# Cross-attention and a top-2 expert layer on one core: statistics and weight pieces moved, a 14-tile early gate, one-hots from 32 small operations

## The chip, the cores and the metric

The kernel runs on one core of a Trainium2 chip. Its five engines are TensorE (PE, whose weight loads are shown as PEld), VectorE (DVE), ScalarE (ACT), GpSimd (POOL) and SyncE (SP, which here only issues transfers). The metric is the device time of one execution in microseconds (us). Each engine has an instruction stream of its own, and the streams meet only at semaphores.

## The reference, cut to what matters

```python
x = x + xattn(layernorm(x), ctx, ctx, abundance, ...)   # x (2, 1024, 256); 16 heads of 16; 64 keys a batch row
x = x + ffn(layernorm(x), gate_w, expert_bias, w1, w2, w3)

def ffn(xf):                                    # 2048 tokens, 8 experts, hidden 704
    scores = softmax(xf @ gate_w.T)
    sel = top_k(scores + expert_bias, 2)        # two experts for each token
    for e in range(8):                          # over the tokens of expert e, times their score
        h = silu(xe @ w1[e]) * (xe @ w3[e])
        out = out + h @ w2[e] * m
    return scatter_add(out, token_idx)
```

## The kernel before, in words

The 2048 tokens are 16 tiles of 128 (`T`). The program has three parts.

**Attention, 20 steps.** Every engine runs a hand-written function `step(t)` for t from 0 to 19, and tiles pass through it shifted against each other: step t makes the scores of tile t, the probabilities of t-1, the attention output of t-2, the second layer norm of t-3 and the gate's logits of t-4, and prepares the queries of tiles t+3 and t+4. Within an engine the order is exactly that of the code, so an instruction that waits holds everything behind it. Names: `x_transpose` (PE, L1165) brings a normalized tile across, `tokens_high` and `tokens_low` (ACT L651, DVE L855) evict it as a high f16 half and the rest, `queries` (PE L1183 to L1185) multiply, `queries_high` and `queries_low` (ACT L659, DVE L862) evict. `top` (DVE L965) is the maximum of the scores, L984 subtracts it, ACT L734 takes the exponential, `probs_over` (PE L1342) transposes the probabilities in two halves and `probs_across` (ACT L770) evicts each half, counting `pt_sb`. PE L1286 makes `o` and L1313 brings it across, DVE L974 and L978 normalize it (`o_inv`, `o_sb`). The transposes of the second norm's rows, the x2T (PE L1270, evicted by ACT L728), write into the PSUM tensor `ptps` that the probabilities use as well, and wait until both halves of the tile before are evicted.

The first layer norm's statistics come in four groups of tiles (`LN_GROUPS`, L192): 0–1, 2–3, 4–7, 8–15. DVE makes them (`first_stats` L825, `first_moments` L830), POOL makes the scales from them (`first_scales`, L471 to L477) and applies them from tile 4 on (`rows_apply`, L524); ACT applies them to tiles 0 to 3. Three instructions that split the output bias in two (L1005 to L1008, the bo chain) stand behind the last group.

**Weights.** The expert weights are loaded in 32 pieces of 1408 or 768 columns, and each is split in two: ACT writes the high f16 half (`piece_high`, L632), then POOL the low one (`piece_low`, L515). The tables `plan` and `late` (L267, L268) give the step of each piece. SP's load of a piece waits for both halves of the piece that had its buffer before. The four late pieces lie where the probabilities were, and so wait for their last use.

**Gate and routing.** The gate (softmax, ranks) is computed for the first `EARLY` tiles while the last steps run and for the others after them: `gate_shift` (L925), `gate_scores` (L933), `beaten`, `ranks` (L951). From the ranks DVE works out a slot for every choice of a token, 39 tiles of 128 slots. A matmul of one-hot matrices (PE L1370, 32 pairs) turns that into the list of tokens by slot. `oneh_b` marks the place within a tile (32 times 128 columns, L1073), `oneh_a` the tile (32 times 39, L1076), and `val_a` is `oneh_a` times the token's number (L1078).

**Experts.** From about 194 us on, 39 tiles are gathered by an indirect transfer (POOL L574, after a copy of the tile's indices, L571), multiplied and added to the output. The change touches nothing here but the first gathers.

## Time and profile before

| | |
|---|---|
| time, median of 3 runs | 438.52 us (437.52 to 440.04) |
| the profiled execution | 439.58 us, its span 437.8 us |
| mean granted TensorE clock | 0.892 of full speed |
| busy PE, DVE, ACT, POOL | 354.1, 240.5, 197.6, 237.0 us |
| chain that ended last, by engine | PE 68%, DVE 10%, DMA 6%, ACT 6%, issue 4%, POOL 1% |

The busy times are averages over parts with different limits: the experts take the half after 194 us with PE almost full, the attention steps run from about 45 to 155 us, and the gate and the routing in between leave PE nearly idle. The rows below are in order of time; an idle time in brackets is that of the engine just before the instruction, with what ended it. Where a row has xN, its time is that of N instructions in a row.

### The profile page before, as it was taken

To read this page: it belongs to the slowest core of one execution; us is meant where nothing else is said; L and a number is where in the kernel's file an instruction comes from. 1 tells how busy PE (TensorE), PEld (TensorE's weight loads), DVE (VectorE), ACT (ScalarE), POOL (GpSimd) and SP (SyncE) were. 2 spreads that over 40 slices of the span, in tenths; PEclk is the share of its full clock that TensorE was granted. 3 is DMA by queue.
4 is the path that set the end of the run, shared out by engine and by line. 5 is a ranking of instruction groups with operands and counts; after the bars stand their busy time and mean duration, and the time that the engine had idled before them with its cause. 6 is when DMAs were issued, how large, how long until landed. Compare 5 with 4: busy or idle time off the path is not lost.

```text
span 437.8 us, 9846 instructions
## 1 busy us (share of the span) xinstructions
PE 354.1 (81%) x2573; PEld 266.7 (61%) x2574; DVE 240.5 (55%) x615; ACT 197.6 (45%) x343; POOL 237.0 (54%) x295
## 2 busy tenths in 40 slices
PE   2676699999888862128899999999999999999830
PEld 1455578888876752115567776767677767776620
DVE  1655776576665247925555555555555555555400
ACT  3567477787877632004333334333344444333300
POOL 6319786675775755041345565655555555664340
PEclk9886898898999655558999999999999999999995
DMA  7923676767895721023777777777777777889546
GB/s 235 317 26 96 187 213 162 198 184 162 241 214 167 238 60 20 0 73 64 122 125 135 136 138 136 135 134 135 133 134 134 135 138 130 133 136 143 95 57 204
DMA packets 121523, 61.53 MB, mean 141 GB/s; under 512 B 97170, under 2 KB 116124, under 8 KB 121468
## 3 DMA queue, kind: packets, MB, share of 16 engines
q1 hardware_dynamic: 113408, 50.45, 49.0%
q0 software_dynamic: 7488, 10.39, 15.6%
q10 hardware_dynamic: 604, 0.41, 0.4%
q8 instruction: 12, 0.20, 0.2%
q14 instruction: 11, 0.09, 0.1%
HBM read 28.88 MB, written 11.60 MB: 92 GB/s over the span
## 4 chain that ended last, share of the span: by engine, by line
PE 68%; DVE 10%; DMA 6%; ACT 6%; issue 4%; POOL 1%; SPq 0%; POOLq 0%; ACTq 0%; DVEq 0%
PE sc L1389 11%; PE sc L1390 10%; PE sc L1391 10%; PE bank L1286 6%; PE bank L1405 5%; PE bank L1408 5%; PE bank L1407 4%; PE bank L1328 3%; PE ptps L1342 3%; ACT w_lo L770 2%; DMA acc<-xn,put_now 2%; DMA arena<-x 2%; PE bank L1299 2%; PE ptps L1270 1%; DMA arena<-arena 1%
## 5 line engine op out<-in xcount | busy, mean ns | idle before, releaser
L1389 PE MATMUL sc<-w_hi,arena 128*128 x312 | 99.1, 318 | 11.8 <-DMA arena<-x 9.9
L605 POOL DMA_INDIRECT acc<-xn,put_now x39 | 62.5, 1601 | 74.4 <-DVE xn L1139 63.4
L1390 PE MATMUL sc<-w_hi,arena 128*128 x312 | 98.8, 317 | 0.0
L1391 PE MATMUL sc<-w_lo,arena 128*128 x312 | 98.7, 316 | 0.0
L797 ACT ACTIVATE arena<-sc,slot_score 128x352 f32<-128x352 f32 x78 | 43.2, 553 | 117.2 <-PE sc L1391 116.1
L1126 DVE SCALAR_TENSOR_TENSOR arena<-sc,slot_score,arena 128x352 f32<-128x352 f32 x78 | 45.5, 584 | 86.0 <-ACT arena L797 84.8
L515 POOL TENSOR_TENSOR w_lo<-stage_w,w_hi 128x1408 f16<-128x1408 f32 (+1 forms) x32 | 72.5, 2275 | 23.9 <-ACT w_hi L632 20.8
L1405 PE MATMUL bank<-w_hi,arena 128*128 x234 | 63.8, 273 | 3.8 <-DMA arena<-arena 2.0
L1408 PE MATMUL bank<-w_lo,arena 128*128 x234 | 61.7, 273 | 0.0
L574 POOL DMA_INDIRECT arena<-table,get_now x39 | 41.3, 1060 | 31.2 <-POOL get_now L571 31.2
L1407 PE MATMUL bank<-w_hi,arena 128*128 x195 | 53.2, 273 | 0.0
L1389 PEld LDWEIGHTS sc<-w_hi,arena 128*128 128x128 f16 x312 | 30.8, 99 | 34.8 <-issue 19.5
L1133 DVE TENSOR_TENSOR arena<-arena 128x64 f16<-128x64 f32 (+2 forms) x117 | 40.1, 398 | 10.1 <-ACT arena L804 9.6
L1391 PEld LDWEIGHTS sc<-w_lo,arena 128*128 128x128 f16 x312 | 30.9, 99 | 16.7
L571 POOL COPY get_now<-arena 128x1 int32 (+1 forms) x39 | 26.8, 688 | 26.1 <-DVE arena L1091 16.2
L1390 PEld LDWEIGHTS sc<-w_hi,arena 128*128 128x128 f16 x312 | 30.9, 99 | 14.5
L804 ACT ACTIVATE arena<-arena 128x704 f16<-128x704 f32 x39 | 30.8, 790 | 18.0 <-DVE arena L1126 18.0
L632 ACT ACTIVATE w_hi<-stage_w 128x1408 f16<-128x1408 f32 (+1 forms) x32 | 35.2, 1103 | 0.2
L1286 PE MATMUL bank<-v_blk,w_lo 128*128 128x34 f32 x256 | 32.2, 283 | 0.2 <-ACT w_lo L770 0.2
L1286 PEld LDWEIGHTS bank<-v_blk,w_lo 128*128 128x128 f32 x256 | 31.8, 202 | 0.8 <-ACT w_lo L770 0.7
L1405 PEld LDWEIGHTS bank<-w_hi,arena 128*128 128x128 f16 x234 | 22.9, 98 | 8.9 <-issue 4.7
L784 ACT ACTIVATE x<-arena 128x256 f16<-128x256 f32 x39 | 15.9, 407 | 22.7 <-DMA arena<-table,get_now 22.7
(187 smaller groups left out, 580.5 us busy)
## 6 DMA issues: line engine op xcount, KB each, us to landing
stage_w<-in_L_ffn_w SPq DMA_DIRECT2D x16, 704.0 KB, 4.7
stage_w<-in_L_ffn_w SPq DMA_DIRECT2D x8, 384.0 KB, 4.6
stage_w<-in_L_ffn_w SPq DMA_DIRECT2D x8, 256.0 KB, 2.6
acc<-arena SPq DMA_DIRECT2D x16, 128.0 KB, 1.8
table<-xn SPq DMA_DIRECT2D x16, 128.0 KB, 2.1
arena<-in_x SPq DMA_DIRECT2D x2, 768.0 KB, 8.2
stage_w<-in_L_ffn_w SPq DMA_DIRECT2D x16, 64.0 KB, 2.5
arena<-arena SPq DMA_TRANSPOSE x53, 5.2
```

The costliest lines, as they stand in the source:

```text
L515: pool.tensor_tensor(w_lo[:, cols], staged[:, :], w_hi[:, cols], ALU.subtract).then_inc(s["wlo"], 1)
L574: pool.indirect_dma_start(out=gx[par], out_offset=None, in_=table[:, :], in_offset=bass.IndirectOffsetOnAxis(ap=get_now[par][:, 0:1], axis ...
L605: pool.indirect_dma_start(out=acc[:, :], out_offset=bass.IndirectOffsetOnAxis(ap=put_now[par][:, 0:1], axis=0), in_=y_sb[par], in_offset=N ...
L797: act.activation(sil[par].rearrange("p (c n) -> p c n", c=2)[:, c, :], h1_ps[:, c, :], ACT.Silu, scale=slot_score[par][:, 0:1]).then_inc(s ...
L1126: dve.scalar_tensor_tensor(out=sil[par][:, cc], in0=h3_ps[:, c, :], scalar=slot_score[par][:, 0:1], in1=sil[par][:, cc], op0=ALU.mult, op1 ...
L1286: ins = pe.matmul(bk7[:, j * 2 * NOUT:(j + 1) * 2 * NOUT], probT[bt % 2][:, j * P:(j + 1) * P], v_blk[:, bt % 2, j, :], start=True, stop=True)
L1389: pe.matmul(ps[:, c, :], gT[par][:, k, :], w_hi[:, cols], start=k == 0, stop=False)
L1390: pe.matmul(ps[:, c, :], gT[par][:, KD + k, :], w_hi[:, cols], start=False, stop=False)
L1391: ins = pe.matmul(ps[:, c, :], gT[par][:, k, :], w_lo[:, cols], start=False, stop=k == KD - 1)
L1405: pe.matmul(bk7[:, 0:D], hT[par][:, c, :], w_hi[:, cols], start=c == 0, stop=False)
L1407: pe.matmul(bk7[:, 0:D], hT[par][:, KF + c, :], w_hi[:, cols], start=False, stop=False)
L1408: ins = pe.matmul(bk7[:, 0:D], hT[par][:, c, :], w_lo[:, cols], start=False, stop=c == KF - 1)
```

## The change

Line numbers below, in the rows of order, are those of each kernel; after the change most lines are some ten further down.

1. **Statistics and bias.** DVE makes group 1 before the first `tokens_low`, group 2 (tiles 4–7) before `queries_low(1)`, and group 3 (tiles 8–15) in step 0 rather than 1, with the bo chain. POOL's scales for group 3 move from step 2 to step 1. On ACT, `queries_evict(0)` goes ahead of `rows_apply(2)`, and the first weight piece into step 0's first part.
2. **Pieces.** Steps 2 and 3 take two pieces each, and the late pieces are written in steps 16 and 17 rather than 16 to 19.
3. **x2T** waits for one eviction fewer: for the first half of the tile before, not for both.
4. **Gate.** `EARLY` is 14 tiles rather than 12. In step 17 DVE writes an f16 copy of the iota row, `iota16`.
5. **One-hots.** `val_a` and its multiplication are gone, `oneh_a` is written in f16. `oneh_b` comes from 32 tensor-scalar operations of 128 columns, all f16, which compare with the offset and multiply by the token's number, both read by a pointer to one value per partition. PE waits for each of them.
6. **Gathers.** The seven gathers outside the loop read their indices where they are, without the copy.

```diff
-        val_a = take(T * TOPK * (J + 1), F16).rearrange("p (n j) -> p n j", j=J + 1)
-        EARLY = T - 4
+        EARLY = T - 2
-        plan = [[], []] + [[0], [0, 1], [0], [1, 0], [1, 1]] * 3 + [[]] * 3
-        late = [[]] * T + [[0], [0], [1], [1]]
+        plan = [[], [], [0, 1], [0, 1], [0], [1, 0], [1, 1]] + [[0], [0, 1], [0], [1, 0], [1, 1]] + [[0]] + [[0, 1]] * 3 + [[]] * 4
+        late = [[]] * T + [[0, 0], [1, 1], [], []]
...
+                for n in at_step[t]:
+                    piece_low(n)
+                if t == T:
+                    pool.wait_ge(s["o_ps"], T - 1)
+                    piece_low(LATE)
                 if t == T + 1:
                     pool.wait_ge(s["o_ps"], T)
-                for n in at_step[t]:
-                    piece_low(n)
-                if t > T:
-                    for n in late_step[t - 1]:
+                    for n in range(LATE + 1, len(PIECES)):
                         piece_low(n)
...
                 queries_high(2)
+                piece_high(at_step[0][0])
                 tokens_high(3)
...
                     queries_low(2)
                     tokens_low(3)
+                    link(dve.tensor_copy(bo16[:, :], bo_all))
+                    link(dve.scalar_tensor_tensor(out=bo_rest, in0=bo16[:, :], scalar=low_rows[:, 0:1], in1=bo_all,
+                                                  op0=ALU.mult, op1=ALU.add))
+                    dve.tensor_copy(bo16[:, :], bo_rest).then_inc(s["bo_s"], 1)
+                    for n in range(8, 12):
+                        first_stats(n)
                     queries_low(3)
-                    for n in range(*LN_GROUPS[2]):
+                    for n in range(12, T):
                         first_stats(n)
-                    first_moments(*LN_GROUPS[2])
+                    first_moments(*LN_GROUPS[3])
...
                     gate_shift(0, EARLY)
+                    dve.wait_ge(s["consts"], N_CONST)
+                    rlink(dve.tensor_copy(iota16[:, :], iota_p[:, :]))
...
+            dve.tensor_tensor(oneh_a[:, :, 0:J], iota_p[:, None, 0:J].broadcast_to([P, NP, J]),
+                              pa[:, :, None].broadcast_to([P, NP, J]), ALU.is_equal).then_inc(s["oneh_ready"], 1)
+            for n in range(NP):
+                dve.tensor_scalar(oneh_b[:, n, :], iota16[:, :], pb[:, n:n + 1], tok_id[:, n // TOPK:n // TOPK + 1],
+                                  ALU.is_equal, ALU.mult).then_inc(s["oneh_ready"], 1)
...
-                    pe.wait_ge(s["pt_sb"], 2 * min(t - 1, T))
+                    pe.wait_ge(s["pt_sb"], 2 * min(t - 1, T) - 1)
...
-                if n % T == 0:
-                    pe.wait_ge(s["oneh_ready"], 2 + n // T)
+                pe.wait_ge(s["oneh_ready"], 2 + n)
...
+                if dyn:
+                    pool.tensor_copy(get_now[par][:, :], idx_get[:, col]).then_inc(s["get_idx"], 1)
+                    pool.wait_ge(s["get_idx"], j - 5)
+                    carry(pool)
+                    rows = get_now[par][:, 0:1]
+                else:
+                    rows = idx_get[:, col]
```

DVE in steps 0 and 1, before, from the statistics that follow `queries_low(3)` up to the instruction ahead of the third `top`:

```order
L825 BN_STATS w_lo<-arena 128x6 x4
L830 BN_AGGR mv_all<-w_lo 128x2 x4
L965 TENSOR_REDUCE top<-sc 128x16
L855 TENSOR_TENSOR arena<-bank,arena 128x256
L984 TENSOR_TENSOR w_hi<-sc,top 128x1024
L862 TENSOR_TENSOR arena<-bank,arena 128x8x32
L855 TENSOR_TENSOR arena<-bank,arena 128x256
L825 BN_STATS w_lo<-arena 128x6 x8
L830 BN_AGGR mv_all<-w_lo 128x2 x8
L1005 CAST bo<-w_lo 128x256
L1006 SCALAR_TENSOR_TENSOR w_lo<-bo,low_rows,w_lo 128x256
L1008 CAST bo<-w_lo 128x256
```

And after, from what follows `tokens_low(3)` up to the same place; the bo chain is L1004 to L1007, `top` is L980, the statistics are L835 and L840:

```order
L1004 CAST bo<-w_lo 128x256
L1005 SCALAR_TENSOR_TENSOR w_lo<-bo,low_rows,w_lo 128x256
L1007 CAST bo<-w_lo 128x256
L835 BN_STATS w_lo<-arena 128x6 x4
L872 TENSOR_TENSOR arena<-bank,arena 128x8x32
L835 BN_STATS w_lo<-arena 128x6 x4
L840 BN_AGGR mv_all<-w_lo 128x2 x8
L980 TENSOR_REDUCE top<-sc 128x16
L865 TENSOR_TENSOR arena<-bank,arena 128x256
L999 TENSOR_TENSOR w_hi<-sc,top 128x1024
L872 TENSOR_TENSOR arena<-bank,arena 128x8x32
L865 TENSOR_TENSOR arena<-bank,arena 128x256
```

The group of eight statistics and the bo chain, which stood ahead of the third `top`, now stand around `queries_low(3)` (L872) ahead of the second; the group of four has left this stretch.

POOL at the end of the attention steps, before, from the last step with planned pieces to the first gather (L539 to L545 are the second norm's scales, one tile each):

```order
L515 TENSOR_TENSOR w_lo<-stage_w_0,w_hi 128x1408
L539 TENSOR_SCALAR ve<-mv 128x1
L543 TENSOR_TENSOR rs<-ve,neg_half 128x1
L545 TENSOR_SCALAR nmr<-mv,rs 128x1
L515 TENSOR_TENSOR w_lo<-stage_w_1,w_hi 128x1408
L515 TENSOR_TENSOR w_lo<-stage_w_0,w_hi 128x768
L515 TENSOR_TENSOR w_lo<-stage_w_1,w_hi 128x768
L571 COPY get_now<-arena 128x1
L574 DMA arena<-table,get_now 128x264
```

And after:

```order
L515 TENSOR_TENSOR w_lo<-stage_w_0,w_hi 128x1408
L539 TENSOR_SCALAR ve<-mv 128x1
L543 TENSOR_TENSOR rs<-ve,neg_half 128x1
L545 TENSOR_SCALAR nmr<-mv,rs 128x1
L515 TENSOR_TENSOR w_lo<-stage_w_1,w_hi 128x1408
L515 TENSOR_TENSOR w_lo<-stage_w_0,w_hi 128x768
L515 TENSOR_TENSOR w_lo<-stage_w_1,w_hi 128x768
L539 TENSOR_SCALAR ve<-mv 128x1
L543 TENSOR_TENSOR rs<-ve,neg_half 128x1
L545 TENSOR_SCALAR nmr<-mv,rs 128x1
L577 DMA arena<-table,arena 128x264 x6
```

The three last pieces now stand ahead of the last tile's scales, not behind them, and the copy ahead of a gather is gone.

DVE's one-hots, before:

```order
L1076 TENSOR_TENSOR arena<-iota_p,arena 128x1248
L1078 TENSOR_TENSOR arena<-arena,tok_id 128x32x39
L1073 TENSOR_TENSOR arena<-iota_p,arena 128x2048 x2
L1085 TENSOR_TENSOR arena<-iota_p,arena 128x312
L1087 TENSOR_REDUCE arena<-arena 128x39
L1090 COPY arena<-bank 128x39
```

And after:

```order
L1081 TENSOR_TENSOR arena<-iota_p,arena 128x32x39
L1084 TENSOR_SCALAR arena<-iota,arena,tok_id 128x128 x32
L1087 TENSOR_TENSOR arena<-iota_p,arena 128x312
L1089 TENSOR_REDUCE arena<-arena 128x39
L1092 COPY arena<-bank 128x39
```

One multiplication and two large comparisons have become 32 small instructions in a row.

## Rows read from the trace of the kernel before

**Rows 1.** Chain that ended last, pieces in order of time: start us, us, engine, what

```profile
29.44 1.32 DVE w_lo L825 x4
...
39.92 2.63 DVE w_lo L825 x8
...
44.80 1.22 DVE top L965
...
72.53 2.12 PE bank L1286 x16
...
82.21 1.71 PE bank L1286 x16
...
88.90 1.71 PE bank L1286 x16
```

**Rows 2.** PE's timeline, 28 to 48: start, us, engine, line, what [idle before <-releaser]

```profile
34.00 0.69 PE L1165 MATMUL bank<-ident,xn 128*128 128x128 f32 x2 [3.61 <-POOL xn L524]
...
40.68 1.97 PE L1286 MATMUL bank<-v_blk,w_lo 128*128 128x34 f32 x16 [0.20 <-ACT w_lo L770]
```

**Rows 3.** DVE's timeline, 9 to 48 us

```profile
20.24 0.42 DVE L862 TENSOR_TENSOR arena<-bank,arena 128x256 f16<-128x256 f32 x1 [2.68 <-ACT arena L659]
...
29.01 0.42 DVE L862 TENSOR_TENSOR arena<-bank,arena 128x256 f16<-128x256 f32 x1 [2.76 <-ACT arena L659]
...
42.57 0.65 DVE L830 BATCH_NORM_AGGREGATE mv_all<-w_lo 128x2 f32<-128x6 f32 x8
43.14 0.89 DVE L1005 CAST bo<-w_lo 128x256 f16<-128x256 f32 x1
...
46.26 0.25 DVE L974 RECIPROCAL o_inv<-bank 128x16 f32<-128x16 f32 x1
```

**Rows 4.** ACT's timeline, 10 to 50 us

```profile
35.95 1.37 ACT L632 ACTIVATE w_hi<-stage_w 128x1408 f16<-128x1408 f32 x1
```

**Rows 5.** POOL's timeline, 24 to 60 us

```profile
39.42 4.46 POOL L515 TENSOR_TENSOR w_lo<-stage_w,w_hi 128x1408 f16<-128x1408 f32 x2
```

**Rows 6.** Waits, 56 to 147: engine line <- waited for: us, times, longest

```profile
PE ptps L1270 <- ACT w_lo L770: 6.3, 13, 0.9
```

**Rows 7.** Timeline of all engines, 88 to 97 us

```profile
88.25 0.41 PE L1270 MATMUL ptps<-ident,xn 128*128 128x128 f32 x2 [0.33 <-ACT w_lo L770]
...
88.70 0.38 ACT L728 ACTIVATE xn2T<-ptps 128x256 f32<-128x256 f32 x1 [0.59 <-PE ptps L1270]
```

**Rows 8.** Timeline of all engines, 135 to 210 us

```profile
159.88 0.26 DVE L925 TENSOR_TENSOR arena<-logits,arena 128x96 f32<-128x96 f32 x1
...
163.22 6.80 POOL L515 TENSOR_TENSOR w_lo<-stage_w,w_hi 128x1408 f16<-128x1408 f32 x3
...
165.21 1.68 DVE L951 TENSOR_SCALAR sel<-arena 128x96 f16<-128x96 f32 x1
...
167.23 1.25 DVE L925 TENSOR_TENSOR arena<-logits,arena 128x32 f32<-128x32 f32 x1
...
171.70 0.18 DVE L951 TENSOR_SCALAR sel<-arena 128x32 f16<-128x32 f32 x1
...
178.86 1.46 DVE L1078 TENSOR_TENSOR arena<-arena,tok_id 128x1248 f16<-128x1248 f32 x1
180.24 4.49 DVE L1073 TENSOR_TENSOR arena<-iota_p,arena 128x2048 f16<-128x2048 f32 x2
```

**Rows 9.** Groups by line and form, DVE: form xcount | busy us, mean ns | idle

```profile
L1045 DVE TENSOR_SCALAR arena<-arena 128x128 f32<-128x128 f32 x2 | 0.4, 224 | 0.0
...
L1093 DVE TENSOR_SCALAR arena<-arena,pad_row 128x39 f32<-128x39 f32 x1 | 0.2, 240 | 0.0
...
L1097 DVE TENSOR_SCALAR arena<-arena 128x39 f32<-128x39 f32 x1 | 0.2, 170 | 0.0
```

**Rows 10.** Stretches: us, busy PE PEld DVE ACT POOL, PEclk, DMA, GB/s

```profile
76.00:80.00 4.00, 4.00 (x16) 3.08 (x15) 0.96 (x2) 2.69 (x5) 1.64 (x2) 0.50 0.66 190
```

**Rows 11.** POOL's timeline, 186 to 190 us

```profile
187.39 1.25 POOL L574 DMA_INDIRECT arena<-table,get_now  x1 [0.94 <-POOL get_now L571]
```

More of the change, by code:

```diff
@@ L150, in xattn_moe @@
         iota_p = sb("iota_p", [P, P])
+        iota16 = sb("iota16", [P, P], F16)
         tok_id = sb("tok_id", [P, T])
@@ L734, in step @@
                     act.activation(prob[(t - 1) % 2], prob[(t - 1) % 2], ACT.Exp).then_inc(s["p_exp"], 1)
-                for n in at_step[t][0:1]:
+                if t > T and here(t, 3):
+                    rows2_apply(t - 3)
+                if late_step[t]:
+                    act.wait_ge(s["pt_ps"], 2 * (t - 1))
+                for n in (at_step[t] + late_step[t])[t == 0:1]:
                     piece_high(n)
+                if t == T + 1:
+                    for n in late_step[t][1:]:
+                        piece_high(n)
                 if here(t, 1):
@@ L847, in _ @@
             dve.wait_ge(s["consts"], N_CONST_MASK)
+            for tt in range(*LN_GROUPS[0]):
+                first_stats(tt)
+            first_moments(*LN_GROUPS[0])
             dve.tensor_reduce(pair_half, head_mask.rearrange("p (i r) -> p r i", r=2), AX.X, ALU.add)\
@@ L869, in spread_keys @@
                                       None, ALU.mult).then_inc(s["kb_dve"], 1)
+            for tt in range(*LN_GROUPS[1]):
+                first_stats(tt)
+            first_moments(*LN_GROUPS[1])
             tokens_low(0)
```

73 lines of the change are left out of this document (21 added, 52 removed).

## The prediction

> **What bounds the kernel now.** I read the chain that ended last first, then the timelines of the engines that it names, the waits of the attention steps, and at the end the rows of the operations that go. Three stretches bear on the change. In the first, up to about 47 us, the chain jumps between DVE and POOL [rows 1]: layer-norm statistics of later tiles, not the work of the tile at hand, are late. The reader is to see there that PE stands idle 3.61 us ahead of a transpose for POOL's normalized rows [rows 2], and that DVE reaches `o_inv` at 46.26 [rows 3] though PE's product had ended at 40.68+1.97 = 42.65 [rows 2]. In the second, the attention steps, PE is nearly full, and the wait that comes back in 13 steps is x2T's for an eviction by ACT [rows 6, 7]. In the third, from 155 to 190 us, PE is idle and DVE's gate and one-hots set the time [rows 8]. The experts behind them change nothing but their start, so what is won ahead of it counts in full.
>
> **The sum's base.** The profiled execution took 439.58 us with a span of 437.8, 1.1 us over the median of 438.52. Differences are worked out in the profiled one and taken from 438.5.
>
> **Early part: -5.3.** Two waits go. (i) The transpose at 34.00 waits for POOL's rows of tile 4, whose scales wait for the statistics of tiles 4–7 at 29.44 [rows 1, 2]. Those are now made about 10 us earlier, in an idle 2.68 us that DVE had ahead of `queries_low(1)` at 20.24 [rows 3], which hides their 1.6 (half of the eight tiles' 2.63 and 0.65). So 3.6 are gained. (ii) Between `o`'s end and `o_inv` lie 46.26-42.65 = 3.6 us, since `top(2)` at 44.80 stands behind eight statistics (2.63), their moments (0.65) and the bo chain (43.14 to 44.80, 1.7) [rows 1, 3]; this block, 4.9 us, moves ahead of `top(1)`. Together 7.2. Against it: step 0 gets 4.9 and gives up 1.6, so 3.3 more. The place to hide it is DVE's idle 2.76 ahead of `queries_low(3)` at 29.01 [rows 3], of which ACT's first weight piece, now ahead of `tokens_high(3)` and by its row 1.37 long [rows 4], takes 1.4. So 3.3-1.4 = 1.9 is pushed on, and 7.2-1.9 = 5.3. POOL's scales for tiles 8–15 are behind pieces 0 and 1 (4.46 [rows 5]) and ahead of rows wanted only at the end of step 1: nothing. The further 768-column pieces of steps 2 and 3 lie beside ACT's and POOL's idle time, and SP's two loads more stand ahead of query transfers that are wanted three steps later: nothing, while that cover lasts. Bounds: -7.2 if all is hidden; -1.5 if step 0 hides nothing (7.2-3.3) and the bo cast, now beside POOL's piece 0 as it was beside pieces 2 and 3 (0.89 us [rows 3, 5]), and the denser pieces cost some 2.4 more.
>
> **Attention steps: -4.3.** x2T waits for one eviction fewer. In the usual step PE's idle time ahead of it is 0.33 [rows 7], and there are 13 such waits with 6.3 in all [rows 6]. The second eviction is still needed, by the matmul of `o` two transposes later, and these take longer than 0.33, so this wait shouldn't come back. Next late is ACT: its idle time ahead of x2T's eviction is 0.59 [rows 7], so that it allows 0.33 and little more. I take 13 x 0.33 = 4.3. Bounds: all of the 6.3; or only -1.5, if ACT in the steps with two pieces gives most of it back.
>
> **End of the steps: -1.0.** Before, the gate collides with POOL's last pieces: the comparison at 165.21 takes 1.68 where the same line takes 0.18 at 171.70, and the subtraction at 167.23 takes 1.25 where 0.26 is usual [rows 8], both while POOL writes three pieces from 163.22 to 170.02. That is 1.5+1.0 = 2.5 us on the path. Now these pieces start as soon as the last `o` ends, ahead of the last tile's scales, and the later gate is free of them. But the early gate's subtraction (159.88) and the new cast of the iota row fall beside them, and behind that cast on DVE the last residual addition waits, then the last norm, x2T and logits. I charge it the 1.5 lost at 165.21. POOL's scales of the last tile are now queued behind the three pieces; they are wanted about when these end. So -2.5+1.5 = -1.0; bounds -2.5 (no collision) and +1.0 (cast and scales both late, 1.5+2.0-2.5). The gate's two tiles more in the early part cost nothing that a row shows.
>
> The page "SBUF — State Buffer" of the Trainium skill, section "Who interferes with whom", says that DVE and GpSimd share one pair of SBUF ports under an exclusive lock, so that the one which comes second stands still for the other's whole instruction. The rows at 165.21 and 171.70 agree. By it the bo cast and the iota cast could each wait for a whole piece of 1408 columns, 2.9 (4.46 x 1408/2176 [rows 5]), where I charge 0.6 and 1.5: 3.7 more, and the sum would be -7.3.
>
> **One-hots: +0.5.** Removed: from 178.86 to 180.24, 1.38, and the two large comparisons, 4.49 [rows 8], 5.87 in all. Added: 32 times p, the step from one small operation to the next. No row shows this form. DVE starts an instruction about 0.08 before the end of the last (178.86+1.46-180.24 [rows 8]), so p is a duration less 0.08. Over 128 columns in f32 with constants it is 0.224; with 39 columns 0.170, and 0.240 with a pointer and a second operation [rows 9]. So 89 columns cost 0.054 and a pointer 0.070. Low: 0.224 less half of the columns' 0.077 for f16, with pointers free: 0.185-0.08 = 0.106, 3.4 in all, -2.5. High: 0.240+0.054, and 0.070 for the second pointer: 0.364-0.08 = 0.284, 9.1, +3.2. Even is p = 5.87/32 = 0.183. The nearest row is that with a pointer and two operations: 0.240 and half of 0.054 for f16 columns give 0.267-0.08 = 0.187; with a little for the second pointer I take 0.20, 6.4 in all: +0.5. PE's 32 waits follow DVE, and behind the last nothing is queued but the copy of the slots, which DVE reaches only after two further operations.
>
> The page "VectorE: DVE Perf Modes" of the Trainium skill, section "The TRN2 errata", speaks against this part: an instruction on SBUF pays a fixed time, which many small tiles pay each. Its table's 58 cycles at 0.96 GHz and a quarter cycle per f16 column would be 94 ns, an estimate from the page, 3.0 us for 32, and the sum -14.4; with the 150 cycles that it measured as the fixed part it would be 190 ns and 6.1, and the sum -11.3.
>
> **Gathers: -0.9.** The first gather starts 0.94 after the copy of its index [rows 11]. This goes; the others lie beside the first tiles' wait. Bounds 0 (the same time passes after DVE's index instead) and -1.1 (with the copy).
>
> **Sum:** -5.3-4.3-1.0+0.5-0.9 = -11.0, so 438.5-11.0 = **427.5 us**.
>
> **Rivals.**
> - *A, cheap small operations.* If p is at its low end, 0.106, pointers being free and f16 columns cheap, the one-hots give -2.5 rather than +0.5: 424.5. For it: constants and pointers both reach DVE ahead of the stream. Against: the row with a pointer is 0.070 longer. Chance 0.14.
> - *B, step 0 becomes the bound.* DVE's moved block meets POOL's first piece, and `top(1)` and `tokens_low(4)` come as late as before; early part -1.5: 431.3. For it: 0.89 for a cast beside pieces [rows 3]. Against: eight statistics beside the pieces took 2.63, twice the 1.32 of four [rows 1]. Chance 0.13.
> - *C, the steps have another clock.* ACT, or the piece on POOL, sets the period, and the gain per step is a third: -1.5, 430.3. For it: ACT's slack is only 0.59. Against: PE has no other idle time there. Chance 0.10.
> - *D, slower: TensorE at its lower level for longer.* The granted clock is 0.50 (1.2 of 2.4 GHz) in 76 to 80 us, with PE busy all of the 4.00 us [rows 10]. A step that ran mostly so, from 72.53 to 82.21, took 9.7; the next, from 82.21 to 88.90, took 6.7 [rows 1]: 3.0 per step. Should five further steps fall there, +15.0 outweighs 11.0: 442.5; it decides from the fourth on (12.0). For it: PE was full in that stretch, so a denser PE is no guard. Against: PE does the same work with less idle time in it, and only one whole step was so slow here. Chance 0.06.
>
> **How the numbers follow.** The forecast as it stands, within some 3 us of 427.5, has 0.48; A 0.14, B 0.13, C 0.10, D 0.06. The remaining 0.09 is no change: B and C together with the dear one-hots, 427.5+3.8+2.8+2.7 = 436.8. About 0.5%, 2.2 us, is what a measurement of this kernel can tell from no change. Faster by more than that are the forecast, A, B and C: 0.85. Same 0.09, slower 0.06. The range is 421.0 to 434.5: below lie A with most of -7.2 and -6.3, above B and C together and some one-hots; it leaves out D, the no-change case and little more.
>
> **What the profile after would show.** Early: the 3.61 ahead of the transpose gone, `o_inv` right after `o`, at about 41. Steps: PE without idle time before x2T, 6.4 per step where the clock is full; if it is still 6.7, C. End: no comparison of the gate over 0.3 us, POOL's last piece done before the later gate begins, and the cast of the iota row near 1.5 us. One-hots: 32 operations in about 6.4 us; 3.4 says A, 9 the dear end. Gathers: the first some 0.9 earlier after DVE's index. The forecast is wrong if `top(1)` moves later than 31 us (B), or if the granted clock is 0.50 in more steps than before (D).

## The result

The changed kernel is faster by more than I forecast. A first comparison of four executions each gave 423.48 us against 438.79 (median), and a ratio of 0.9577 (95% interval 0.949 to 0.9664); a second one (e0 below) gave 423.9 and 0.9657 (0.9619 to 0.9696). Executions that fall behind the others of their kernel at a lower clock are left out of the ratios, so that two (418.37 and 422.10) stand behind the first and five behind the second. So the gain is 15 us by the larger sample and 18.5 by the first, where I had 11.0 and a range down to 421.0; the mean of the first two, 420.2, lies below the range. By the larger one the time would be 423.5 (0.9657 of 438.5), inside it.

The executions of one and the same changed kernel differ with TensorE's mean granted clock: spans of 431.5 us at 0.882, 424.1 at 0.897, 421.0 to 422.1 at 0.903, 420.3 at 0.908 and 416.6 at 0.922. That is 3.7 us for each 0.01. The rows of the changed kernel here are from e0's trace, with a span of 424.1 us at 0.897. From the page: TensorE's granted clock in 40 slices of the span, in tenths of full speed, first of the changed kernel, then of the kernel before.

```profile
PEclk9985899998997555579999999999999999999995
```

```profile
PEclk9886898898999655558999999999999999999995
```

Both have a dip in the fourth slice and the low level in the routing. From the sixth slice to the twelfth, in the attention steps, the kernel before has three slices of 8 and the changed kernel one; in the thirteenth, still in the steps, it is 9 before and 7 now. The page's tenths hide how long single steps were, so I cut the execution at marks that both traces have:

| stretch (us) | before | changed (e0) | difference | forecast |
|---|---|---|---|---|
| start to the first `o_inv` | 46.26 | 41.25 | -5.0 | -5.3 |
| to the end of the last `o` | 108.89 | 102.30 | -6.6 | -4.3 |
| to the end of the last ranks | 16.73 | 15.50 | -1.2 | -1.0 |
| to `oneh_a` | 5.49 | 5.49 | 0 | 0 |
| to the copy of the slots | 8.30 | 9.54 | +1.2 | +0.5 |
| to the first gather | 1.72 | 1.35 | -0.4 | -0.9 |
| to the end | 250.41 | 248.67 | -1.7 | 0 |

The first row differs between executions: in the seven other traces whose code is the same up to there, `o_inv` first starts at 39.33 to 40.68, so that e0's -5.0 is the smallest gain of the eight and -6.9 the largest.

**Early part.** DVE and POOL in the changed kernel (start, us, engine, line, what, [idle before <-releaser]):

```profile
25.53 2.43 DVE L1004 CAST bo<-w_lo 128x256 f16<-128x256 f32 x1
...
28.52 0.29 DVE L1007 CAST bo<-w_lo 128x256 f16<-128x256 f32 x1
...
32.36 1.19 DVE L980 TENSOR_REDUCE top<-sc 128x16 f32<-128x1024 f32 x1
...
41.25 0.26 DVE L989 RECIPROCAL o_inv<-bank 128x16 f32<-128x16 f32 x1 [2.06 <-PE bank L1288]
```

```profile
24.97 2.85 POOL L515 TENSOR_TENSOR w_lo<-stage_w,w_hi 128x1408 f16<-128x1408 f32 x1 [0.89 <-ACT w_hi L634]
```

The idle 3.61 of [rows 2] is gone, and `o_inv` (L989) follows its product: what it waits for is PE's L1288, not statistics. The bo cast is the dear place: 2.43, where it was 0.89 in [rows 3]. It ends at 27.96, 0.14 behind POOL's piece (24.97+2.85 = 27.82), while the like cast three rows on takes 0.29. `top(1)` starts at 32.36 rather than 31.09.

**A step.** PE in the changed kernel, then the row of before that belongs to [rows 7]:

```profile
90.70 0.61 PE L1260 MATMUL sc<-arena 128*128 128x128 f16 x8
91.15 0.39 PE L1272 MATMUL ptps<-ident,xn 128*128 128x128 f32 x2
91.37 0.38 PE L1167 MATMUL bank<-ident,xn 128*128 128x128 f32 x2
91.59 1.60 PE L1288 MATMUL bank<-v_blk,w_lo 128*128 128x34 f32 x13
```

```profile
87.31 0.61 PE L1258 MATMUL sc<-arena 128*128 128x128 f16 x8
```

Before, the scores of L1258 start at 87.31 and x2T at 88.25, 0.94 later; now 0.45 (90.70 to 91.15). The wait had cost 0.49, not the 0.33 of its idle time: without a wait the transposes also start before the scores have ended (91.15 against 91.31).

**End and routing.** All engines of the changed kernel from 140 us on:

```profile
143.64 6.04 POOL L515 TENSOR_TENSOR w_lo<-stage_w,w_hi 128x1408 f16<-128x1408 f32 x3 [2.63 <-PE bank L1288]
...
148.42 1.39 DVE L940 TENSOR_TENSOR arena<-logits,arena 128x112 f32<-128x112 f32 x1
149.73 0.21 DVE L1029 CAST iota<-iota_p 128x128 f16<-128x128 f32 x1
149.98 0.42 DVE L1034 TENSOR_TENSOR arena<-bank,arena 128x256 f32<-128x256 f32 x1
...
155.61 0.22 DVE L966 TENSOR_SCALAR sel<-arena 128x112 f16<-128x112 f32 x1
...
156.42 0.17 DVE L939 TENSOR_REDUCE arena<-logits 128x2 f32<-128x16 f32 x1
...
158.88 0.17 DVE L966 TENSOR_SCALAR sel<-arena 128x16 f16<-128x16 f32 x1
...
164.54 1.46 DVE L1081 TENSOR_TENSOR arena<-iota_p,arena 128x1248 f16<-128x1248 f32 x1
165.92 7.23 DVE L1084 TENSOR_SCALAR arena<-iota,arena,tok_id 128x128 f16<-128x128 f16 x32
...
174.31 0.18 DVE L1093 TENSOR_SCALAR arena<-arena 128x39 int32<-128x39 f32 x1
...
175.43 1.25 POOL L577 DMA_INDIRECT arena<-table,arena  x1 [22.11 <-DVE arena L1093]
```

POOL's three pieces now start with the last `o` and are over before the later gate, as forecast, and the later gate's subtraction no longer takes the 1.25 of [rows 8]. The early gate's takes 1.39 beside them, and the cast of the iota row, behind it, 0.21. The 32 small operations take 7.23 where [rows 8] has 1.38 and 4.49. The first gather starts 0.94 after the end of DVE's index instruction (174.31+0.18 = 174.49 to 175.43), as long as it started after the copy of its index in [rows 11].

### The profile page after: what moved, and what is told of

It is laid out like the page before. It is cut to its first block, busy times and chain, and to the rows that moved or that the text cites. A ratio compares the mean times of both kernels' runs of the same rounds, so it can differ in the third digit from the quotient of the medians.

```text
span 425.0 us, 9847 instructions
## 1 busy us (share of the span) xinstructions
PE 356.1 (84%) x2573; PEld 267.2 (63%) x2574; DVE 241.3 (57%) x645; ACT 197.4 (46%) x343; POOL 236.8 (56%) x288
## 4 chain that ended last, share of the span: by engine, by line
PE 72%; DVE 9%; DMA 7%; issue 4%; ACT 3%; POOL 2%; SPq 1%; POOLq 0%; ACTq 0%; DVEq 0%
PE sc L1390 11%; PE sc L1392 10%; PE sc L1391 10%; PE bank L1288 8%; PE bank L1406 5%; PE bank L1409 5%; PE bank L1408 4%; PE bank L1330 4%; PE ptps L1344 4%; DMA acc<-xn,put_now 2%; DMA arena<-x 2%; DVE arena L1084 2%; PE bank L1301 2%; DMA w_hi<-n_L_xattn_in_proj_weight 1%; POOL w_lo L515 1%
## 5 line engine op out<-in xcount | busy, mean ns | idle before, releaser
L577 POOL DMA_INDIRECT arena<-table,get_now x32 | 35.2, 1101 | 25.5 <-POOL get_now L571 25.5
L1288 PE MATMUL bank<-v_blk,w_lo 128*128 128x34 f32 x256 | 34.6, 294 | 1.6 <-ACT w_lo L780 1.5
L1288 PEld LDWEIGHTS bank<-v_blk,w_lo 128*128 128x128 f32 x256 | 33.0, 209 | 4.4 <-ACT w_lo L780 4.1
L577 POOL DMA_INDIRECT arena<-table,arena x7 | 7.8, 1114 | 35.8 <-DVE arena L1093 22.1
L780 ACT ACTIVATE w_lo<-ptps 128x512 f32<-128x512 f32 x32 | 19.0, 595 | 16.3 <-PE ptps L1344 16.1
```

Of the source, the lines that this page charges most:

```text
L577: pool.indirect_dma_start(out=gx[par], out_offset=None, in_=table[:, :], in_offset=bass.IndirectOffsetOnAxis(ap=rows, axis=0)).then_inc(ga ...
L1288: ins = pe.matmul(bk7[:, j * 2 * NOUT:(j + 1) * 2 * NOUT], probT[bt % 2][:, j * P:(j + 1) * P], v_blk[:, bt % 2, j, :], start=True, stop=True)
```

## The experiments

Medians of the executions that the ratios rest on, ratios to the kernel before that ran beside them; of e4 and e11 there is one execution each. The kernel before took 439.0 beside e0 to e3, 437.0 beside e5 to e7 and 440.1 beside e8 to e10, so across these groups the ratios are to be compared and not the medians.

| run | median us | ratio (95%) | mean clocks |
|---|---|---|---|
| e0, the changed kernel | 423.9 | 0.9657 (0.9619 to 0.9696) | 0.897 to 0.903 |
| e1, x2T's wait back | 429.0 | 0.9788 (0.974 to 0.9835) | 0.900 to 0.914 |
| e2, one-hots back | 419.6 | 0.9577 (0.9533 to 0.9622) | 0.903 to 0.922 |
| e3, early part back | 428.6 | 0.9764 (0.9728 to 0.98) | 0.896 to 0.907 |
| e5, before with x2T's wait | 428.0 | 0.9792 (0.9749 to 0.9834) | 0.900 to 0.910 |
| e6, extra matmuls in step 1 | 418.3 | 0.96 (0.9548 to 0.9652) | 0.916 to 0.924 |
| e7, extra matmuls in the routing | 421.1 | 0.9618 (0.9565 to 0.967) | 0.912 to 0.931 |
| e8, bo chain earlier | 420.7 | 0.9597 (0.9531 to 0.9663) | 0.907 to 0.921 |
| e9, one-hots, choices innermost | 419.6 | 0.9523 (0.9454 to 0.9592) | 0.906 to 0.926 |
| e10, all four together | 414.3 | 0.9419 (0.9365 to 0.9473) | 0.934 to 0.941 |

### e0: the same kernel again

> The changed kernel once more, unchanged, to see how its time hangs on the granted clock. Three executions so far had mean granted clocks of 0.900, 0.908 and 0.922 with spans of 425.0, 420.3 and 416.6 us. Theory S (the terms of the sum are right in kind, and what goes beyond them is clock): the spans lie on that line, some 3.8 us for each 0.01 of mean clock, and in a trace with a higher clock the one-hots still take 7.1 us, the stretch from the end of the last attention product to the last comparison of the gate still 15 to 16 us, and a full-clock step still 6.2 us. Theory K (a term itself is larger than the sum had it): those stretches differ between executions by as much as the time does.

Theory S held. The spans lie on the line given above. In the first trace of the changed kernel (span 425.0) the four stretches from the last `o` to the first gather are 15.49, 5.50, 9.54 and 1.34, so they agree with this one to 0.01 us; what differs between executions is the attention steps and, by 1 to 2 us, the experts.

### e1: x2T's wait back

```diff
-                    pe.wait_ge(s["pt_sb"], 2 * min(t - 1, T) - 1)
+                    pe.wait_ge(s["pt_sb"], 2 * min(t - 1, T))
```

> The changed kernel with x2T waiting for both evictions again. Theory S with the steps as read after the change (6.2 to 6.3 us at the full clock, against 6.7 before): 14 steps times 0.45 = 6.3 us slower, so about 426.5 where the changed kernel has 420. If only the 0.33 of the usual idle time is given back, 4.3: 424.5. Rival (the piece tables and not this wait make the steps shorter): within 1 us of the changed kernel, and its full-clock steps stay at 6.2.

Measured 429.0, 5.2 slower than e0. The steps show why it is neither 6.3 nor 4.3. From the starts of the 16 matmuls of `o` (L1286 or L1288) in each trace, the length of each step in us:

```
before  10.89 6.83 6.69 7.27 9.69 6.68 6.74 8.02 7.27 6.51 6.45 6.45 6.48 6.52 8.51
e1       6.05 6.83 6.68 7.28 6.74 6.68 6.74 6.69 7.27 6.50 6.45 6.45 6.45 6.44 8.63
e2       6.06 6.27 6.25 6.76 6.27 6.25 6.23 6.25 6.77 6.26 6.21 6.22 6.21 6.21 7.68
e0       9.54 6.27 6.25 6.77 6.27 6.25 6.23 6.25 6.76 7.53 6.22 6.21 6.21 7.68 7.73
e5      10.97 6.27 6.25 6.77 7.68 6.21 6.23 6.25 6.77 6.26 6.21 6.22 6.21 6.21 7.68
```

e1 and e2 have no step off the pattern but the last. With the old wait eight steps are longer by 0.43 to 0.56, the five behind them by 0.23 to 0.24: 5.0 us in all. The last step and the odd ones (9.69, 8.02, 7.68, 7.53) are the clock: the same step of the same code is 6.21 in one execution and 7.68 in another. So is the first step's 9.54 in e0 against 6.06 in e2, but in the kernel before and in e5 that step holds as well the 3.6 us that `o_inv` waits. With the wait back TensorE has more idle time, and yet e1's mean clocks (0.900 to 0.914) are not below e0's: less idle time in the steps does not by itself bring a higher clock.

### e5: that wait alone, in the kernel before

> The kernel before with x2T waiting for one eviction fewer and nothing else. Putting the wait back in the changed kernel cost 5 us in the time, but between two executions with the full clock from 40 to 130 us the steps took 103.3 with the old wait and 95.9 with the new: 7.5. Theory S: 14 to 16 steps of 0.45 to 0.5, 6.3 to 7.5 us faster where the clock is as before, about 432. My prediction's term was 4.3: 434.7. Rival (the gain needs the new piece tables, since ACT's order was the cause of the wait): under 2 us, 437 or more.

428.0, 9.0 faster than the 437.0 beside it, more than both numbers. In its trace the last `o` ends at 144.76 rather than 155.15, and the table parts this: 5.0 is the 13 steps as in e1, and the step of 9.69 is 7.68, the one of 8.02 is 6.25 where 6.69-0.44 = 6.25 is its length at the full clock. So the wait's removal is worth 5 and the changed pattern of low-clock stretches about 4 more. It does not need the piece tables.

### e2: the one-hots back

```diff
-            for n in range(NP):
-                dve.tensor_scalar(oneh_b[:, n, :], iota16[:, :], pb[:, n:n + 1], tok_id[:, n // TOPK:n // TOPK + 1],
-                                  ALU.is_equal, ALU.mult).then_inc(s["oneh_ready"], 1)
+            one_hot_b(0)
+            one_hot_b(1)
```

> The changed kernel with the two large comparisons and the multiplication back, and without the f16 copy of the iota row. The rows read 7.22 us for the 32 small operations and 5.87 for what they replaced: theory S gives 1.35 us faster less nothing, about 418.6 where the changed kernel has 420. Rival (PE's matmuls, which follow each small operation closely, win back what DVE loses): no faster, or up to 1 us slower.

419.6, 4.2 faster than e0, where 1.35 was expected. The stretch itself, `oneh_a` to the copy of the slots, is 8.29 against 9.54, 1.25. The rest lies ahead of it: the first step is 6.06 rather than 9.54 and two later ones are at their full-clock length, in code that is the same up to the iota cast. That is the clock of these executions (0.903 to 0.922 against 0.897 to 0.903), and why it was higher here is open.

### e3: the early part back

```diff
-            for tt in range(*LN_GROUPS[2]):
-                first_stats(tt)
-            first_moments(*LN_GROUPS[2])
             queries_low(1)
...
                     tokens_low(5)
+                    for n in range(*LN_GROUPS[3]):
+                        first_stats(n)
+                    first_moments(*LN_GROUPS[3])
+                    link(dve.tensor_copy(bo16[:, :], bo_all))
```

> The changed kernel with the statistics, the bo chain, POOL's third scales and ACT's first steps in the order of before. Theory S: the first normalization of the attention output, 46.26 us before and 40.59 now, moves back by 5.7 us, and so does the end: about 425.7 where the changed kernel has 420. Rival (clock): the early order sets which steps run at the lower level, and the difference is some 3 us larger or smaller per step that falls to the other level, 2.7 to 11.7 in all.

428.6, 4.7 slower than e0. In its trace `o_inv` starts at 44.92, 3.7 later than in e0, and every stretch from the last `o` to the first expert matmul is as in e0 within 0.13.

### e4: the price of the forms

```diff
+            probe(lambda n: dve.tensor_scalar(oneh_b[:, n, :], iota16[:, :], 3.0, 5.0, ALU.is_equal, ALU.mult))
+            probe(lambda n: dve.tensor_scalar(oneh_b[:, n, :], iota16[:, :], pb[:, n:n + 1], None, ALU.is_equal))
+            probe(lambda n: dve.tensor_scalar(oneh_b[:, n, :], iota_p[:, :], pb[:, n:n + 1],
+                                              tok_id[:, n // TOPK:n // TOPK + 1], ALU.is_equal, ALU.mult))
```

> The changed kernel with extra operations ahead of its 32 small ones, whose results are written over: three times 16 of 128 columns (f16 with two constants; f16 with one pointer and one operation; f32 iota with two pointers and two operations), and two large ones of 2048 columns in f16 (a comparison with the offset spread over the columns; a product of two plain operands). It prices the forms; its time means nothing. The real form steps by 0.223 us. Theory F (a fixed price per instruction): all three small forms step by 0.20 to 0.23, and the large f16 comparison is well below the 2.25 us of its f32 form, some 1.1 to 1.5. Theory P (the pointers): constants step by 0.11 to 0.15 and each pointer adds 0.04 to 0.07. The f32 iota tells what f16 brings: nothing by F, up to 0.07 by P.

DVE's rows in e4, the last of them the real 32:

```profile
157.08 1.73 DVE L1089 TENSOR_SCALAR arena<-iota 128x128 f16<-128x128 f16 x16
158.85 2.69 DVE L1090 TENSOR_SCALAR arena<-iota,arena 128x128 f16<-128x128 f16 x16
161.57 4.19 DVE L1091 TENSOR_SCALAR arena<-iota_p,arena,tok_id 128x128 f16<-128x128 f32 x16
165.80 2.29 DVE L1093 TENSOR_TENSOR arena<-iota,pb 128x2048 f16<-128x2048 f16 x1
168.13 1.23 DVE L1095 TENSOR_TENSOR arena<-arena 128x2048 f16<-128x2048 f16 x1
...
170.76 7.22 DVE L1100 TENSOR_SCALAR arena<-iota,arena,tok_id 128x128 f16<-128x128 f16 x32
```

Theory P: 0.108 with constants (1.73/16), 0.168 with one pointer, 0.226 with two, so 0.06 for each pointer on average (the form with one pointer also has one operation fewer, and no row parts the two); with the f32 iota 0.262. The large comparison in f16 takes 2.29, no less than in f32, but a plain f16 product of the same size 1.23.

### e6 and e7: extra work for TensorE

```diff
+                if t == 1:
+                    fill_early(0, 30)
                 if here(t, 1):
                     pe.wait_ge(s["p_exp"], t)
                     probs_over(t - 1, 0)
+                if t == 1:
+                    fill_early(512, 26)
```

> The changed kernel with 56 extra matmuls of 128 columns on TensorE in step 1, in two places where it waits 2.5 and 2.0 us (for the exponential, for tile 4's tokens); their results are not used. In all traces so far the granted clock is 0.62 to 0.66 in 30 to 40 us, right behind these idle times, and in some executions it stays low up to 48. Theory I (the idle time ahead is why the clock falls there): the granted clock in 30 to 40 stays near 1.0, the end of the steps comes 2 to 5 us earlier, and the mean clock of the six executions rises to 0.91 or more. Rival (the clock falls for another reason, such as the load itself): 0.6 in 30 to 50 as before, and the time within 1.5 us of the changed kernel or some tenths longer.

Stretches of e0, then of e6 (us, busy PE, PEld, DVE, ACT, POOL with counts, granted clock, DMA share, GB/s):

```profile
34.00:38.00 4.00, 4.00 (x24) 3.59 (x25) 2.13 (x4) 2.09 (x5) 3.73 (x5) 0.50 0.60 159
38.00:42.00 4.00, 4.00 (x20) 3.72 (x19) 1.91 (x5) 2.59 (x3) 4.00 (x4) 0.50 0.48 160
```

```profile
34.00:38.00 4.00, 3.33 (x33) 2.94 (x32) 2.41 (x5) 4.00 (x7) 3.80 (x5) 1.00 0.17 38
38.00:42.00 4.00, 3.66 (x17) 2.78 (x17) 2.24 (x4) 2.62 (x5) 4.00 (x3) 0.62 0.73 226
```

With TensorE busy in the two gaps the granted clock stays at 1.00 up to 38 us where it was 0.50, `o_inv` comes at 38.14 rather than 41.25, and the five executions have mean clocks of 0.916 to 0.924. This is theory I, for this dip: in the twelve traces without extra matmuls in step 1 the granted clock falls somewhere between 30.0 and 33.4 us, in the two with them, e6's and e10's, at 38.9 and 38.2. In the time less is shown. e6's trace is that of the slowest of its six executions (span 424.2), and its last `o` ends at 142.59, only 1.0 earlier than e0's, where 2 to 5 were expected: its last step took 10.17 rather than 7.73, as it did (10.10) in e7, which lacks these matmuls. By the ratios the gain is 2.5 us, and their intervals still overlap a little.

```diff
             ins.then_inc(s["prefix_ps"], 1)
+            fill(10)
...
             ins.then_inc(s["slots_ps"], 1)
+            fill(14)
```

> The changed kernel with 24 extra matmuls of 512 columns on TensorE in the routing: ten behind the prefix sums, where it waits 5.5 us, and 14 between the slots and the first expert, where it waits 8.5; their results are not used. The clock is 0.50 from about 135 us on, and comes back 5 to 6 us behind the first expert's start, in the changed kernel and in the one before. Theory I: with TensorE busy before, the clock is at its full level when the experts start, and their first 5.5 us take half: 2 to 2.8 us faster, the stretch from the first expert matmul to the end 240.5 to 241.5 rather than 242 to 244. Rival (the level comes back by time alone): no change, or up to 1 us longer if the last of the extra matmuls hold up the first expert.

e0, then e7, around the first expert, which starts at 181.97 and 180.62:

```profile
180.00:184.00 4.00, 2.03 (x8) 1.04 (x9) 0.53 (x2) 0.15 (x1) 1.90 (x2) 0.50 0.57 133
184.00:188.00 4.00, 4.00 (x21) 2.32 (x20) 0.58 (x1) 0.70 (x2) 0.00 (x0) 0.72 0.00 0
```

```profile
176.00:180.00 4.00, 1.40 (x5) 0.40 (x3) 1.51 (x6) 0.83 (x2) 1.40 (x2) 0.91 0.37 92
180.00:184.00 4.00, 3.38 (x13) 1.82 (x14) 0.00 (x0) 0.00 (x0) 0.95 (x1) 0.57 0.44 100
184.00:188.00 4.00, 4.00 (x29) 2.64 (x27) 1.95 (x6) 2.36 (x5) 0.00 (x0) 1.00 0.01 4
```

The extra matmuls brought the clock to 0.91 in 176 to 180; they end 3.2 us ahead of the first expert, and in 180 to 184 it is 0.57 again. In 184 to 188 it is 1.00 where e0 has 0.72. From the first expert matmul to the end, the stretch that the expectation names, e7 takes 240.9; e0 takes 242.2, and the other traces without these matmuls up to 243.9. That is within theory I's 240.5 to 241.5, though its condition (busy up to the start) was met only in part. e10 has 18 of these matmuls rather than 14 behind the slots; they end 2.7 us ahead of its first expert:

```profile
176.52 0.32 PE L1420 MATMUL sc<-w_hi,arena 128*128 x1 [2.68 <-DMA arena<-x]
```

There the granted clock is 1.00 from the start (in 176 to 180 us), and the stretch is 239.8. So the rival, that the level comes back by time alone, is out: with TensorE busy shortly before, the experts start at the full level. In the whole time e7 is not clear of e0, as the intervals of their ratios overlap.

### e8: the bo chain out of POOL's way

```diff
             dve.wait_ge(s["consts"], N_CONST_PREP)
+            link(dve.tensor_copy(bo16[:, :], bo_all))
+            link(dve.scalar_tensor_tensor(out=bo_rest, in0=bo16[:, :], scalar=low_rows[:, 0:1], in1=bo_all,
+                                          op0=ALU.mult, op1=ALU.add))
+            dve.tensor_copy(bo16[:, :], bo_rest).then_inc(s["bo_s"], 1)
...
-                    link(dve.tensor_copy(bo16[:, :], bo_all))
-                    link(dve.scalar_tensor_tensor(out=bo_rest, in0=bo16[:, :], scalar=low_rows[:, 0:1], in1=bo_all,
-                                                  op0=ALU.mult, op1=ALU.add))
-                    dve.tensor_copy(bo16[:, :], bo_rest).then_inc(s["bo_s"], 1)
```

> The changed kernel with the three instructions of the bo chain ahead of step 0, where POOL splits no piece. In the changed kernel the first of them takes 2.44 us beside POOL's first piece (24.29 to 27.14) and ends with it; 0.30 is its price alone. Theory L (the two engines exclude each other there, and the moved block is on the path): the cast takes 0.30, the chain about 1.1, and the first normalization of the attention output comes 2.0 us earlier, by the 2.0 that TensorE waits for tile 4's tokens; end -1.5 to -2.5, about 421.5 to 422.5 where the changed kernel has some 424. Rival (that wait is hidden by the product of the probabilities, which needs ACT's eviction): under 0.7 us.

DVE and PE in e8, then in e9, where the chain stands as in the changed kernel:

```profile
20.14 0.87 DVE L878 TENSOR_SCALAR arena<-sc,w_hi 128x512 f16<-128x512 f16 x2
...
21.33 0.28 DVE L926 CAST bo<-w_lo 128x256 f16<-128x256 f32 x1
...
31.56 1.19 DVE L984 TENSOR_REDUCE top<-sc 128x16 f32<-128x1024 f32 x1
...
33.32 1.11 PE L1344 MATMUL ptps<-ident,w_hi 128*128 128x128 f32 x4 [2.50 <-ACT w_hi L737]
...
40.44 0.26 DVE L993 RECIPROCAL o_inv<-bank 128x16 f32<-128x16 f32 x1 [0.92 <-PE bank L1288]
```

```profile
32.08 1.08 PE L1357 MATMUL ptps<-ident,w_hi 128*128 128x128 f32 x4 [2.50 <-ACT w_hi L741]
34.76 0.39 PE L1198 MATMUL bank<-arena 128*128 128x256 f16 x1 [1.60 <-DVE arena L872]
...
40.68 0.26 DVE L996 RECIPROCAL o_inv<-bank 128x16 f32<-128x16 f32 x1 [0.67 <-PE bank L1301]
```

The cast takes 0.28, and from the operation ahead of it to `top(1)` it is 31.56-20.14 = 11.4, where the first trace of the changed kernel has 31.69-18.69 = 13.0: so far theory L. What it says of the path is not borne out. The granted clock falls and rises at the same times, to 0.1 us, in e8 and in e9 up to 39 us, so these two can be compared. The 1.60 that PE waited for tile 4's tokens is gone, but the chain in its new place brings the exponential that PE waits for 1.24 later (33.32 for 32.08), and `o_inv` comes 0.24 earlier. That is less than the 0.7 of the rival. The ratio is 0.006 below e0's, 2.6 us, with intervals that overlap; that the chain is the cause is not shown.

### e9: the choices innermost

```diff
+            act.activation(iota_rep, iota_p[:, :, None].broadcast_to([P, P, T]), ACT.Copy)
...
+            for h in range(2):
+                dve.tensor_tensor(oneh_b[:, h], iota_rep, halves_of(pb16, P)[:, h], ALU.is_equal)
```

> The changed kernel with its one-hots written another way: all operands f16, the 32 choices as the innermost columns, so that both operands have neighbouring columns (the iota row is spread once by ACT into a free weight buffer); two comparisons of 2048 columns, one of 1248 and one product of 1248, and no pointers. The probe's rows: 1.23 us for 2048 columns of plain f16 operands, 2.29 where one operand is spread over the innermost columns. By these 2 x 1.23 + 2 x 0.75 = 4.0, where the changed kernel takes 1.38 + 7.14 = 8.5: 4.5 us faster, about 419.5. Rival 1: a comparison of this form isn't faster than 2.29, 7.4 in all: 1.1 us faster. Rival 2: TensorE reads its operands at a stride of 16, and its 32 matmuls take longer than the 1.4 us behind the last comparison that hide them: a part of the gain is lost there.

```profile
160.40 0.81 DVE L1093 TENSOR_TENSOR arena<-stage_w,pa 128x1248 f16<-128x1248 f16 x1
161.25 0.81 DVE L1095 TENSOR_TENSOR arena<-arena,tok 128x1248 f16<-128x1248 f16 x1
161.97 2.35 DVE L1097 TENSOR_TENSOR arena<-stage_w,pb 128x2048 f16<-128x2048 f16 x2
...
163.25 2.72 PE L1385 MATMUL bank<-arena 128*128 128x39 f16 x32 [6.63 <-DVE arena L1097]
...
166.07 0.20 DVE L1105 COPY arena<-bank 128x39 f32<-128x39 f32 x1 [0.84 <-PE bank L1385]
```

4.0 us of operations (160.40 to 164.24 is 3.84, when the next one starts), as worked out. Rival 2 is there too: TensorE's last matmul ends at 165.97 and the copy of the slots waits 0.8 for it. In the kernel before, 16 of these matmuls with neighbouring columns took 0.72 (from 182.58), here 32 take 2.72, both at a granted clock of 0.50: 0.045 and 0.085 each. The stretch is 5.67 rather than 9.54, 3.9 less. The time is 4.3 less than e0, and the intervals of the two ratios do not overlap.

### e10: all together

> What the runs speak for, together: the changed kernel with the bo chain ahead of step 0, 30 extra matmuls of TensorE in step 1, 28 in the routing, and the one-hots with the choices innermost. Theory: -2.0 (bo chain), -2.4 (extra matmuls in step 1, as the first normalization came 40.6 to 38.1 with them; the two overlap, so -3 together), -4.5 (one-hots), -1.5 (extra matmuls ahead of the experts): about 9 us below the changed kernel's 424, 415. Rival (the clock gives it back in other steps, as it did with part of the wait's gain): 418 to 420.

414.3 us, 9.6 below e0 and 25.9 below the 440.1 of the kernel before beside it: faster than both, and near the 415 of the theory. Of its terms the 2.0 of the bo chain is not borne out by e8; how the 9.6 divide is not shown.

### e11: the early gate behind the last norm

```diff
-                if t == T + 1:
-                    gate_shift(0, EARLY)
...
                     dve.bn_aggr(mv2[:, :], st2[:, :]).then_inc(s["ln2_mv"], 1)
+                if t == T + 1:
+                    gate_shift(0, EARLY)
...
+                if t == T + 2:
+                    piece_low(len(PIECES) - 1)
```

> The changed kernel with the first subtraction of the early gate and the iota cast behind the last tile's residual and norm statistics, not ahead of them, and POOL's last weight piece behind the last tile's scales. In the changed kernel that subtraction takes 1.39 us beside POOL's pieces, and the last residual, whose product is ready at 147.3, starts at 149.46. The stretch from the last attention product to the last ranks is 15.5 in all executions of the changed kernel. Theory N (the last tile's norm, transposes and logits set that stretch): 2 us less, about 13.5. Rival (DVE's work for the early gate sets it, 7.5 us from its first subtraction to its ranks, after which the late gate comes): 15.0 or more, since that work only starts later.

```profile
143.18 0.41 DVE L1032 TENSOR_TENSOR arena<-bank,arena 128x256 f32<-128x256 f32 x1
...
144.46 0.28 DVE L942 TENSOR_TENSOR arena<-logits,arena 128x112 f32<-128x112 f32 x1
...
145.61 1.64 POOL L515 TENSOR_TENSOR w_lo<-stage_w,w_hi 128x768 f16<-128x768 f32 x1
...
145.74 1.64 DVE L950 TENSOR_TENSOR arena<-arena 128x112 f32<-128x112 f32 x1
...
151.17 0.22 DVE L968 TENSOR_SCALAR sel<-arena 128x112 f16<-128x112 f32 x1
...
151.49 0.17 DVE L941 TENSOR_REDUCE arena<-logits 128x2 f32<-128x16 f32 x1
...
153.95 0.17 DVE L968 TENSOR_SCALAR sel<-arena 128x16 f16<-128x16 f32 x1
```

The residual (143.18) starts 4.45 behind the last `o` rather than 6.43, the subtraction takes 0.28, and nothing is won: 15.39 from the last `o` to the last ranks. The number is the rival's, but the collision was moved and not removed: L950, another operation of the early gate, now takes 1.64 beside POOL's last piece, 0.28 in e0. What the stretch would be without any collision is open. The early gate ends at 151.39, and the later one follows at 151.49. In the changed kernel the two chains, the early gate and the last tile's logits, end within 0.6 us of each other (155.83 and 156.42). That DVE's work for the early gate is on the path there is shown by e2: without the iota cast the stretch is 15.24, 0.26 less.

## Why the prediction was wrong, point by point

**Early part, right.** -5.3 forecast, -5.0 in e0's trace, 4.7 in e3's time. Both waits went, and the loss was where I put it, in step 0. Its cause was off: I charged the bo cast nothing beyond its 0.89, and the cast grew to 2.43. The page "SBUF — State Buffer" of the Trainium skill, section "Who interferes with whom", has the engine that comes second wait for the other's whole instruction; the row agrees, as the cast ends 0.14 behind POOL's piece. Yet the cast is worth little on the path: with it elsewhere `top(1)` stands 1.6 nearer to the operation ahead, but `o_inv` comes only 0.24 earlier (e8 beside e9). My sign against the forecast, `top(1)` later than 31, came true (32.36) and misled: rival B, an early part of -1.5, did not come.

**Attention steps, mis-sized, and the larger miss; here is the step that failed.** The mechanism is right: PE has no wait ahead of x2T now. At the full clock it is 5.0 in 13 steps, not 4.3, since the idle time of 0.33 leaves out the overlap that a wait prevents. ACT did not take it back (rival C). What I put at nothing is a gain from the clock. In the profile of before two steps, of 9.69 and 8.02, ran partly at the lower level; with the same wait at the full clock e1 has 6.74 and 6.69 there, so 3.0 and 1.3 us of them are the clock. In e0 these two are 6.27 and 6.25, while two others grew to 7.53 and 7.68. That is 6.6 for the steps rather than 5.0 in e0's trace; in e5's time it is about 4 more than the 5.0; and in e2's trace, with the same code up to there, the last `o` ends 8.2 earlier than in e0's. I had named the clock as a rival, D, and only on the slower side, from the argument that PE was full where it was low. The failing step is this: a clock that moves between executions belongs on both sides of the range. With -4 for it the range would have reached 417.

**End of the steps: the number right (-1.2 for -1.0), the mechanism not.** I charged the iota cast 1.5. It took its 0.2, and the early gate's subtraction paid 1.1 (1.39, where e11 has 0.28) instead; that the two come to about what I had charged is luck. The two tiles more, which I called free, lengthen three operations of the early gate by 0.13 each (1.09, 1.09 and 1.07 in e0, 0.96, 0.96 and 0.94 before) and shorten the same three of the later gate by as much (0.29 for 0.42). I had missed one collision of before: the multiplication at 169.21 took 0.86 beside the pieces, where e0's later gate has 0.18.

**One-hots: the direction right, mis-sized.** 0.223 a step rather than 0.20, +1.2 rather than +0.5, inside the bounds. Two pointers cost 0.12 together, 0.06 each on average; I had given the second about 0.01. The estimate from the page "VectorE: DVE Perf Modes" of the Trainium skill, section "The TRN2 errata", 94 ns, has its nearest row in e4's 108 ns with constants; pointers are not in it. Rival A is out.

**Gathers: mis-sized.** -0.4 rather than -0.9. The 0.94 did not belong to the copy: it passes after DVE's index instruction as well, which was my bound of 0.

**The sum.** With the terms as measured: -5.0-5.0-1.2+1.2-0.4 = -10.4, close to the -11.0 forecast, in part because the misses cancel (+0.3-0.7-0.2+0.7+0.5). No run takes back the end of the steps or the gathers alone; these two terms are read from the traces, which agree there to 0.01 us. In e0's trace 13.7 is won, and the other 3.3 are 1.6 in the steps and 1.7 behind the first gather, where the program is the same and the traces of the changed kernel and its variants run from 248.7 to 250.6. The medians are 1.4 further apart than the two traces. That the clock sets the steps beyond the 5.0 is shown by their lengths, and by e6 for the dip at 34 to 38 us. The 18.5 of the first comparison rest on two executions with mean clocks of 0.908 and 0.922, of which no trace is kept; that they owe the rest to the clock is read from the line of the spans and from e2's trace, and that the result fell below the range and not into it is partly a matter of which executions were drawn. Which steps fall to the lower level in which execution is not settled by these runs, and so neither is why e2's executions had a higher one.

## What to carry to other kernels

An idle time ahead of a waiting TensorE instruction is a lower bound of what the wait costs: read the distance from the start of the instruction ahead, with and without the wait. Price a small vector operation by its operands, a pointer is 0.06 us each time, and lay out a broadcast compare so that both operands have neighbouring f16 columns, with an eye on the matmul that reads the result at a stride. When an operation that collides with another engine's is moved, look at what it pushes in its new place, and which operation collides now (e8, e11). Where the granted clock differs between steps and executions, a range should allow for it on both sides.

## What the runs showed of the hardware

- The same step of the same code is 6.21 us (e2) or 7.68 (e0), by the granted clock; 56 matmuls with unused results in two gaps kept it at 1.00 in 34 to 38 us (e6) where it had been 0.50 (e0). With 18 such matmuls up to 2.7 us ahead of the first expert it was 1.00 at the start of the experts, and these took 239.8 us to the end (e10) rather than 242.2 to 243.9.
- A comparison of 2048 f16 columns with one operand spread over the innermost columns takes 2.29 us (e4), as in f32 (4.49 for two, [rows 8]); with both operands' columns side by side 1.18 (2.35 for two, e9).
- TensorE reads both operands of a matmul at a stride of 16 f16 elements: 32 matmuls of 39 columns took 2.72 us (e9), 0.085 each, where with neighbouring columns it was 0.045 each (16 in 0.72, the kernel before), both at 0.50.
- A cast of 256 columns from f32 to f16 took 2.43 us beside a GpSimd instruction of 2.85 us and ended 0.14 us behind it (e0); by itself it took 0.28 (e8).
